# Output stage of a graph network: the residual addition on GpSimd, the blend one chunk ahead on VectorE

## The edit

GpSimd gets a block of its own in this stage: for each chunk it waits for a new semaphore (`mixed`), adds x to the blend in place and signals `sum`. VectorE's part up to the leaky ReLU becomes a function `blend(c)`, and the loop runs `blend(c + 1)` ahead of the statistics of chunk c. The weights (`lead`) and their exponential (`own`) move one chunk ahead as well. The sizes, the buffers and the loads stay as they were.

```diff
             act.wait_ge(s_w, 1)
             own(0)
+            own(1)
             for c in range(NC):
                 act.wait_ge(s_var, c + 1)
                 if c >= 2:
                     act.wait_ge(s_scale, c - 1)
                 nc.scalar.activation(std[:, c % 2, :], mom.square[:, c % 2, :], ACT.Sqrt, bias=eps[:, :],
                                      scale=1.0 / D).then_inc(s_std, 1)
-                if c + 1 < NC:
-                    own(c + 1)
+                if c + 2 < NC:
+                    own(c + 2)
                 if c:
                     apply(c - 1)
             apply(NC - 1)
+
+        @block.gpsimd
+        def _(pool):
+            for c in range(NC):
+                pool.wait_ge(s_mixed, c + 1)
+                t = total[:, c % TURNS, :, :]
+                nc.gpsimd.tensor_tensor(t, t, x[:, c % TURNS, :, :], ALU.add).then_inc(s_sum, 1)
...
-            lead(0)
-            for c in range(NC):
+            def blend(c):
                 h, p = c % TURNS, c % 2
                 t = total[:, h, :, :]
                 dve.wait_ge(s_part, c + 1)
...
                 st.link(nc.vector.tensor_tensor(t, t, near[:, :, :], ALU.add))
-                st.link(nc.vector.scalar_tensor_tensor(t, t, 0.01, t, ALU.mult, ALU.max))
-                nc.vector.tensor_tensor(t, t, x[:, h, :, :], ALU.add).then_inc(s_sum, 1)
+                nc.vector.scalar_tensor_tensor(t, t, 0.01, t, ALU.mult, ALU.max).then_inc(s_mixed, 1)
+
+            lead(0)
+            blend(0)
+            lead(1)
+            for c in range(NC):
+                h, p = c % TURNS, c % 2
+                t = total[:, h, :, :]
+                if c + 1 < NC:
+                    blend(c + 1)
                 dve.wait_ge(s_sum, c + 1)
                 if c >= 2:
                     dve.wait_ge(s_std, c - 1)
                 mom.take(nc, st, t, c).then_inc(s_var, 1)
-                if c + 1 < NC:
-                    lead(c + 1)
+                if c + 2 < NC:
+                    lead(c + 2)
                 dve.wait_ge(s_std, c + 1)
```

More of the change, by code:

```diff
@@ L1523, in node_out @@
             s.sem(k) for k in ("w", "less", "part", "sum", "dve", "var", "std", "scale", "norm"))
+        s_mixed = s.sem("mixed")
         s_in = [s.sem(f"in{h}") for h in range(TURNS)]
```

## The program it belongs to

```python
self_idx = jnp.arange(n)
snd = jnp.concatenate([senders, self_idx])
rcv = jnp.concatenate([receivers, self_idx])
...
att = ex / denom[rcv]
out = jax.ops.segment_sum(sent * att, rcv, num_segments=n)
return jax.nn.leaky_relu(out)
...
x = _layernorm(x + _L3_gnn_ref(x, ...), axis=-1)
return x
```

## Baseline

| what | value |
|---|---|
| median of 3 runs | 7743.26 us (7741.16 to 7757.35) |
| profiled execution, its own time | 7770.87 us |
| span of the profile | 7769.1 us |
| VectorE (DVE) busy | 4031.2 us, 52% |
| ScalarE (ACT) busy | 2784.4 us, 36% |
| GpSimd (POOL) busy | 4683.6 us, 60% |
| TensorE matmul (PE) busy | 2861.9 us, 37% |

### Its profile

One profiled execution on the slowest core, in us unless ns is written; L12 is line 12 of the kernel. 1 busy time (PEld: TensorE's weight loads), 2 busy tenths in 40 slices (PEclk: granted clock), 3 DMA queues, 4 the chain that ended last, 5 costly groups with the idle time before them and its releaser, 6 DMA issues. The chain is left out here.

```text
span 7769.1 us, 60081 instructions
## 1 busy us (share of the span) xinstructions
PE 2861.9 (37%) x12038; PEld 1991.4 (26%) x12038; DVE 4031.2 (52%) x12504; ACT 2784.4 (36%) x8973; POOL 4683.6 (60%) x4550
## 2 busy tenths in 40 slices
PE   2599598543451032244440122330000024885000
PEld 1244444343440022244430122330000023553000
DVE  7455355495665532385665422563331144777267
ACT  3365355484332322263333322350000034443046
POOL 6666677776774777407766677127677721774710
PEclk9999799765555555565555555665555556887555
DMA  4100511492222322382213322672221154221133
GB/s 161 29 27 27 214 38 36 101 231 58 49 48 62 88 49 48 107 260 44 48 43 84 73 47 48 200 226 49 44 43 36 35 156 143 50 51 33 47 144 127
DMA packets 597131, 661.01 MB, mean 85 GB/s; under 512 B 370160, under 2 KB 439058, under 8 KB 596764
## 3 DMA queue, kind: packets, MB, share of 16 engines
q1 hardware_dynamic: 451660, 501.94, 20.2%
q0 software_dynamic: 145104, 155.24, 11.3%
HBM read 363.35 MB, written 302.63 MB: 86 GB/s over the span
## 5 line engine op out<-in xcount | busy, mean ns | idle before, releaser
L2127 POOL DMA_INDIRECT step_rows<-EG,ptrS x784 | 794.4, 1013 | 248.2 <-issue 198.7
L740 PE MATMUL spline_psV<-spline_Wr,spline_scaled 128*128 128x320 f32 (+1 forms) x2352 | 809.4, 471 | 0.0
L1759 POOL DMA_INDIRECT pair<-HH,tabS_src x392 | 466.5, 1190 | 413.5 <-POOLq L75 294.6
L2208 DVE SCALAR_TENSOR_TENSOR step_rows<-pair,step_rows 128x256 f32<-128x256 f32 x392 | 149.2, 422 | 894.4 <-DMA step_rows<-EG,ptrS 894.4
L763 ACT ACTIVATE spline_tmp<-spline_psV,hat 128x64 f32<-128x64 f32 x1960 | 423.5, 338 | 409.2 <-PE spline_psV L740 409.2
L2183 ACT ACTIVATE step_share<-step_run,rz 128x64 f32<-128x64 f32 x1568 | 394.1, 335 | 411.0 <-DVE step_run L2222 411.0
L2410 DVE SCALAR_TENSOR_TENSOR deg_run<-deg_run,tabD_keep,deg_rows 128x64 f32<-128x64 f32 x585 | 167.6, 287 | 684.0 <-DMA deg_rows<-EG,ptrD 508.4
L687 POOL DMA_INDIRECT byD<-spline_run,tabD_endown x392 | 389.2, 993 | 176.0 <-issue 101.8
L740 PEld LDWEIGHTS spline_psV<-spline_Wr,spline_scaled 128*128 128x128 f32 (+1 forms) x2352 | 389.2, 191 | 353.6 <-issue 229.7
L2355 POOL DMA_INDIRECT deg_rows<-EG,ptrD x392 | 400.4, 1021 | 124.0 <-issue 119.0
L2136 POOL DMA_INDIRECT byS<-step_res,tabS_endown x392 | 395.9, 1010 | 119.5 <-issue 119.5
(11 more groups left out here) (658 smaller groups left out, 10091.4 us busy)
## 6 DMA issues: line engine op xcount, KB each, us to landing
EG<-att_share SPq DMA_DIRECT2D x98, 256.0 KB, 2.3
EG<-step_share SPq DMA_DIRECT2D x98, 256.0 KB, 2.2
byD<-sort_z SPq DMA_DIRECT2D x25, 528.0 KB
hidden_agg<-byD SPq DMA_DIRECT2D x25, 528.0 KB, 7.4
H<-hidden_hrow SPq DMA_DIRECT2D x25, 528.0 KB, 6.6
HH<-nfirst_rout SPq DMA_DIRECT2D x25, 528.0 KB, 2.9
HH<-nent_rout SPq DMA_DIRECT2D x25, 528.0 KB, 4.4
runs<-spline_run SPq DMA_DIRECT2D x98, 132.0 KB, 1.7
```

Of the source, the lines that this page charges most:

```text
L740: ins = nc.tensor.matmul(psV[q % 2][:, j, 0:K * D], scaled[0:k, g % 2, c, t * P:(t + 1) * P], Wr[0:k, c, :, :].rearrange("k b o -> k (b o) ...
L1759: nc.gpsimd.indirect_dma_start(out=pair[:, at, 0:ROW], out_offset=None, in_=HH[:, :], in_offset=bass.IndirectOffsetOnAxis(ap=srcS[:, at:at ...
L2127: nc.gpsimd.indirect_dma_start(out=rows[:, r, t, :], out_offset=None, in_=EG[:, :], in_offset=bass.IndirectOffsetOnAxis(ap=ptrS[:, at:at + ...
```

## A guess before measuring

VectorE was taken to bound the output stage. From 7743.3 us, 31.3 us for 25 additions came off and 2 us for the end came back, giving 7714 us, between 7705 and 7737 us.

## Timing with the edit

Run time stayed within half a per cent, down by 0.35%.

| | median | range |
|---|---|---|
| before, 13 runs | 7750.25 us | 7741.16 to 7761.56 |
| changed, 13 runs | 7729.03 us | 7714.17 to 7742.29 |

The ratio is 0.9965, with a 95% interval of 0.9955 to 0.9975: the change makes the kernel 0.35% faster. The runs of one kernel spread over 20 to 28 us, about as much as the gain or more, and the first load of the output stage is issued at 7428.59 us in the trace after and at 7438.52 us in the trace before, although the code ahead of it is the same. The length of the stage, from that first load to the end of the span, is therefore the sharper measure: 7769.1 - 7438.52 = 330.6 us before and 7736.1 - 7428.59 = 307.5 us after, so the stage is 23.1 us shorter.

What follows compares the result with a forecast made beforehand.

Steps and rivals of the forecast that it cites:

- 1.25 us per chunk go, and GpSimd's addition is hidden: Output stage: x's addition leaves VectorE's path, 1.25 us for each of 25 chunks, 31.3 us; GpSimd has 10.8 us for it.
- The wait for the exponential stays: Output stage, each chunk: VectorE's 0.90 us wait stays, since the exponential moves one chunk ahead together with the blend.
- The end gives back about 2 us: End of stage: last statistics come some 4 us after the ones before, ScalarE still in a 5.39 us application; about 2 us lost.
- The way to the slower side: GpSimd's addition doubles the 2.12 us statistics: 0.87 us lost per chunk, about 7765 us; little weight, slower given 0.07.

## Looking back

### Why the prediction was right

**Main cause.** The output stage is bound by VectorE, and the change takes one of its five operations on 128 x 1024 elements, the addition of x, off its path. The period of a chunk fell from 12.04 to 10.88 us, and the stage of 25 chunks from 330.6 to 307.5 us; the kernel's time is 0.9965 of the time before (0.9955 to 0.9975). Neither half of the change does this by itself. With the early blend alone, VectorE still adding, the kernel stayed where it was (7758.95 us against 7761.22 us; ratio 0.9993, 0.9978 to 1.0007). With GpSimd adding but the blend left in its place, it became slower (7788.6 us; 1.0036, 1.0021 to 1.0051), since VectorE then waited 2.45 us in each chunk for an addition that it does itself in 1.25 us.

**The time.** The forecast was 7714 us, between 7705 and 7737, and 7729.03 us were measured. Of the 15 us between them, 7 are the starting point, which was 7743.26 us in 3 runs and came out as 7750.25 us over 13. The other 8 are the gain, forecast at 29.3 us and measured at 21.2 us by the medians.

**1.25 us per chunk go, and GpSimd's addition is hidden: right.** The prediction had no duration for the addition and argued that a whole period of 10.8 us is there to hide it. It took 2.34 us, and in the steady stretch no statistics waited for the sum. The step from statistics to statistics fell by 1.16 us: 1.25 for the addition and 0.11 because the statistics no longer read the result of the operation just ahead, less 0.21 for the first operation of the moments (line 938 of the kernel), which GpSimd's addition holds up. That so little was lost is in part luck. A whole period is not by itself enough to hide the addition: started later within the same period it held VectorE for 2.20 us in each chunk (told below). It cost 0.21 us because it starts 0.16 us behind the statistics and is only 0.23 us longer than they are, and the prediction had no length for it.

**The wait for the exponential stays: right.** It was 0.90 us in each chunk and is 0.90 us. The exponential and the blend moved ahead together, so their distance stayed the same.

**The end gives back about 2 us: right in size.** The last statistics were expected to come so soon behind the ones before that ScalarE would still be busy. It was: when the last variance was ready, ScalarE was in its 16 scalings, and VectorE waited 2.04 us for the last square root, against 0.38 us before.

**The way to the slower side: not the form that was feared, but near.** The fear was that the statistics double beside GpSimd's addition, and it was given little weight because the statistics read one tensor and what follows them is small. The first half of the reason held: they took 2.11 us beside it and 2.12 without. The second did not: what GpSimd holds are VectorE's operations with two SBUF inputs, and a small one is held as long as the addition lasts. In the changed kernel the addition starts with the statistics and outlasts them by little, so only one small operation is held, 0.40 us instead of 0.19. With the addition of x left out altogether, those 0.21 us came back (period 10.67 us). With GpSimd's addition started behind the moments instead, it held a 16-element operation for 2.20 us, the period rose to 11.84 us, and the kernel was as slow as before (7761.68 us against 7761.22 us; ratio 1.0001, 0.9984 to 1.0017). The gain thus hangs on where the addition falls.

**What the sum missed.** It took 25 additions of 1.25 us off, put 2 us back for the end, and so gave a gain of 31.3 - 2 = 29.3 us; the stage gained 23.1. Read from the two traces, the missing 6.2 us are made up of:

- 5.2 us for the first operation of the moments, in total 9.8 us over 25 chunks instead of 4.6;
- 2.1 us at the start, where the addition of chunk 0 has no statistics beside it: it runs next to the weights of chunk 1, one of whose operations takes 2.33 us instead of 0.18 (rows below);
- 3.4 us of waiting for the load of the last chunk;
- less 2.7 us, from 25 x 0.11 us for the statistics that no longer wait for the operation just ahead.

That is 8.0 us; the 1.8 us between this and 6.2 are about 0.8 us less waiting for the exponential in total (20.3 instead of 21.1 us), 0.4 us less for the first load, 0.3 us less for the end than forecast, and a rest of 0.3 us. The start in the changed kernel:

```profile
7441.81 2.34 POOL L1590 TENSOR_TENSOR nout_total<-nout_total,nout_x 128x1024 f32<-128x1024 f32 x1 [14.96 <-DVE nout_total L1623]
7441.84 2.33 DVE L1605 TENSOR_TENSOR nout_top<-nout_less,lN 128x16 f32<-128x16 f32 x1
```

**The last load.** The weights of a chunk are now formed one chunk earlier, so each load has one period less to arrive, and the period itself is shorter. This comes from the order of SyncE's program: GpSimd's addition for chunk 20, which frees the buffers of the last chunk, ends at 7657.92 + 2.35 = 7660.27 us, 8.2 us before the load is issued. The load stands behind a store that waits for ScalarE, and is issued right after it (SPq is SyncE's queue):

```profile
7657.92 2.35 POOL L1590 TENSOR_TENSOR nout_total<-nout_total,nout_x 128x1024 f32<-128x1024 f32 x1 [8.54 <-DVE nout_total L1623]
...
7668.12 0.34 SPq L1545 DMA_DIRECT2D out<-nout_normed  x1
7668.50 0.29 SPq L1537 DMA_DIRECT2D nout_x<-x  x1
```

For full chunks nothing waits. The last chunk has 53 of 128 partitions, and its three loads of 212.0, 212.0 and 218.6 KB crawl: the next listing, of DMA between 7640 and 7736 us in the changed kernel in 40 slices, shows 26 to 29 GB/s between the stores, where full chunks pass 300.

```profile
GB/s 362 2 5 336 325 221 0 191 285 383 21 0 222 26 27 26 29 26 230 26 26 231 26 28 14 0 106 113 0 0 150 72 26 193 0 14 20 27 26 3
```

At 26 GB/s the 658 kB (642.6 KB) need 25 us; the last of them was issued at 7669.66 and VectorE was let go at 7696.97, 27.3 us later. In all four kernels with the early blend VectorE was let go 27.3 to 27.7 us after this issue. It was ready to go on 27.1 us after it with VectorE adding, 25.6 us with GpSimd adding late, 23.9 us in the changed kernel and 23.3 us without an addition, so it waited 0.4, 1.8, 3.4 and 4.4 us. A kernel that issues this load ahead of the store was not tried.

The Trainium skill (DMA: Bandwidth & Descriptors, on why a DMA increments its semaphore by 16) says that a copy is spread over the largest number of engines up to 16 that divides the sizes of its slowest dimension, which leaves one engine for 53 partitions. The trace agrees: while this load runs alone, at 26 GB/s, the mean busy share of the 16 DMA engines is 0.06, which is one engine's worth (columns: us; PE, PEld, VectorE, ScalarE and GpSimd busy; clock, DMA share, GB/s):

```profile
7671.00:7679.00 8.00, 0.00 (x0) 0.00 (x0) 6.69 (x19) 7.12 (x20) 0.14 (x1) 0.50 0.06 26
```

### What to carry to other kernels

An operation moved to a slower engine pays only if the order of work gives that engine time: here 2.34 us on GpSimd replaced 1.25 us on VectorE and still won, because the consumer was put a whole period behind the producer. When GpSimd is to work beside VectorE, look at what VectorE runs in that time: here its operations with one SBUF input passed and those with two were held until GpSimd had finished, so the start of GpSimd's work is worth choosing. Pulling a consumer one stage ahead takes a period from its loads unless they are issued earlier too, and the slowest load, here that of the odd last chunk, shows it first.

### What the runs showed of the hardware

- A VectorE operation with two SBUF inputs that comes while GpSimd's addition runs does not get a share but waits for its end: a 16-element operation ended 0.03 us after the addition (7609.19 and 7609.16), after 2.20 us instead of 0.17. Statistics with one input took 2.11 us beside the addition and 2.12 us without it, a reciprocal with one input took 0.25 us beside it as elsewhere, and the addition itself 2.34 us beside them and 2.34 us beside an idle VectorE. The Trainium skill (SBUF — State Buffer, on who interferes with whom) says that a VectorE instruction with two SBUF inputs contends with a GpSimd instruction that reads SBUF, that the ports they share are an exclusive lock, and that a VectorE instruction with at most one SBUF input outside the two-port modes does not contend; the runs agree.
- GpSimd's addition of 128 x 1024 float32 took 2.34 us where VectorE's took 1.22 us, 1.9 times as long.
- A VectorE operation that does not read its predecessor's result starts 1.14 us after the start of a 1.23 us predecessor; one that reads it, with a semaphore between them, starts 1.25 us after it.
- A load into 53 partitions ran at 26 to 29 GB/s; loads into 128 partitions passed 300 GB/s.
